# An adaLN transformer block: the kernel's head rearranged, and twelve products of the identity ahead of the first projections

## The edit

The stored parts now lie by part, dimension and head, and the rows of a stack are interleaved, so that a stack is loaded by three DMAs where there were six; for that the columns of the q and k weights are permuted on ScalarE after their load. The modulation's first two vectors are made as columns at once, where they were made as rows and transposed. GpSimd's clearing of the first value rows moves ahead of the norm, its other constants behind it, and the ones of the stacks go from VectorE to GpSimd. The statistics of the norm are issued without a wait between each pair. The modulation's store and broadcast (which leave out two vectors now) go behind the second unit's stacks, and the first expert's weights and the null rows go from the second unit to the fourth. TensorE runs ten products of the identity with itself repeated four times after the transposes of the condition, and two after the first transposes of the normed rows; they write bank st[2], which is not read before a later product starts it anew.

```diff
-Q_PART = (0, 0, 0, 1, 1, 2)
-K_PART = (0, 1, 2, 0, 1, 0)
+
+
+
+PART_AT = ((0, 1, 2), (2, 1, 0))
+RUNS = ((3, (0, 0), slice(0, KS, 2)), (2, (0, 1), slice(1, 64, 2)), (1, (0, 2), slice(65, KS, 2)))
 STACKS = 3
...
     "value_sum": ((0.214, 0.232), (0.175, 0.098)),
-    "constants": (None, None, None, (-0.539, 0.064)),
-    "ones": (None, None, None, (0.164, 1.16)),
+    "constants": (None, None, None, (-0.5, -0.5)),
     "modulation": (None, None, (-0.038, 0.48), None),
-    "mods_out": (None, None, (0.939, 1.497), None),
+    "mods_out": (None, None, (1.3, 1.3), None),
     "route_1": ((-0.72, -0.7), (-0.69, -0.4), (-0.38, -0.35), (-0.3, -0.1), (-0.1, 0.1)),
...
             spread(s, "constants", [("constants", 1)])
-            spread(s, "ones", [("ones", n) for n in range(STACKS)])
         if s == -2:
             spread(s, "modulation", [("modulation",)])
...
-        split_dram = nc.dram_tensor("split_dram", [UNITS, 2, P, 3, T], BF16)
+        split_dram = nc.dram_tensor("split_dram", [UNITS, 2, 3, HD, HU, T], BF16)
         max_dram = nc.dram_tensor("max_dram", [UNITS, HU, 3, T], BF16)
-        mod_dram = nc.dram_tensor("mod_dram", [B, 5 * D], F32)
+        mod_dram = nc.dram_tensor("mod_dram", [B, 3 * D], F32)
         gb_dram = nc.dram_tensor("gb_dram", [B, D], F32)
         routed_dram = nc.dram_tensor("routed_dram", [HS_ROWS, ROW], F32)
         sum_dram = nc.dram_tensor("sum_dram", [N + P, D], F32)
...
         wmod_sb = probs_all[:, 0:DK * 6 * D].rearrange("p (j n) -> p j n", j=DK)
+        wqk_rows = z_all[0][:, 0:2 * DK * D].rearrange("p (w j n) -> p w j n", w=2, j=DK)
...
             sp.dma_start(wmod_sb[:, :, 0:512], wmod_cols[:, :, 0:512]).then_inc(wmod_loaded[0], 16)
             for n, w in enumerate((wq, wk)):
-                sp.dma_start(wqk_sb[:, n], w.rearrange("(j p) n -> p j n", p=P)).then_inc(attn_w_loaded, 16)
+                sp.dma_start(wqk_rows[:, n], w.rearrange("(j p) n -> p j n", p=P)).then_inc(qk_loaded, 16)
             sp.dma_start(wv_sb, wv.rearrange("(j p) n -> p j n", p=P)).then_inc(attn_w_loaded, 16)
             sp.dma_start(wo_sb[:, :, :], wo.rearrange("(j p) n -> p j n", p=P)).then_inc(attn_w_loaded, 16)
             sp.dma_start(gate_sb[:, :, :], gate_w.rearrange("(j p) n -> p j n", p=P)).then_inc(attn_w_loaded, 16)
...
@@ -514,10 +518,6 @@
             early = 0
             for key in STEPS:
-                if key == ("constants", 1):
-                    sp.wait_ge(pool_const, NULL_MADE)
-                    sp.dma_start(routed_dram[NULL_ROW:NULL_ROW + P, :], null_rows[:, :]).then_inc(null_stored, 16)
-                    sp.dma_start(sum_dram[N:N + P, :], null_rows[:, 0:D]).then_inc(x1_stored, 16)
                 if key[0] == "weights":
                     e = key[1]
                     if e in (1, 2, 3):
...
@@ -538,17 +538,18 @@
                 if key[0] == "mods_out":
                     sp.wait_ge(mod_ready, 1)
-                    sp.dma_start(mod_dram[:, :], mod_rows[:, 0:5 * D]).then_inc(mod_stored, 16)
+                    sp.dma_start(mod_dram[:, :], mod_rows[:, 2 * D:5 * D]).then_inc(mod_stored, 16)
                     sp.dma_start(gb_dram[:, :], mod_rows[:, 5 * D:6 * D]).then_inc(gb_stored, 16)
                     sp.wait_ge(mod_stored, 16)
                     for n, half in enumerate((mods_early, mods_late[:, :, :, :])):
                         sp.dma_start(half.rearrange("p b m d -> p b (m d)"),
-                                     mod_dram[2 * n:2 * n + 2, 2 * D:5 * D].partition_broadcast(P)).then_inc(mods_loaded, 16)
+                                     mod_dram[2 * n:2 * n + 2, :].partition_broadcast(P)).then_inc(mods_loaded, 16)
                 if key[0] == "split":
                     _, u, w = key
                     sp.wait_ge(low_ready, 2 * u + w + 1)
-                    sp.dma_start(split_dram[u, w], parts[w]).then_inc(parts_stored[w], 16)
+                    sp.dma_start(split_dram[u, w].rearrange("a d h t -> (d h) a t"),
+                                 parts[w]).then_inc(parts_stored[w], 16)
                     if w == 1:
                         for v in range(2):
@@ -557,13 +558,16 @@
                                 sp.wait_ge(st_filled, 2 * SLOTS * (u - STACKS + 1))
                             stack = (q_stack, k_stack)[v][u % STACKS]
-                            for g in range(NTERMS):
-                                part = (Q_PART, K_PART)[v][g]
-                                src = split_dram[u, v, :, part, :].rearrange("(h d) t -> d h t", d=HD)
-                                sp.dma_start(stack[g * HD:(g + 1) * HD, :, :], src).then_inc(stack_loaded[u % STACKS], 16)
-                    if early < EARLY and u == 1 and w == 1:
+                            for n, first, rows in RUNS:
+                                src = split_dram[u, v, first[v]:first[v] + n]
+                                sp.dma_start(stack[rows, :, :],
+                                             src.rearrange("a d h t -> (a d) h t")).then_inc(stack_loaded[u % STACKS], 16)
+                    if early < EARLY and u == 3 and w == 1:
                         load_weights(early, first_w_loaded)
                         early += 1
+                        sp.wait_ge(pool_const, NULL_MADE)
+                        sp.dma_start(routed_dram[NULL_ROW:NULL_ROW + P, :], null_rows[:, :]).then_inc(null_stored, 16)
+                        sp.dma_start(sum_dram[N:N + P, :], null_rows[:, 0:D]).then_inc(x1_stored, 16)
                 if key[0] == "h2_cols" and key[1] % TT == TT - 1:
                     b = key[1] // TT
...
@@ -632,19 +636,18 @@
                                      pattern=[[-1, P]], channel_multiplier=1))
             made(CAUSAL_MADE)
+            own(pool.memset(v_rows[0], 0.0))
+            const(pool.memset(v_rows[0][:, :, :, HD:HD + 1], 1.0))
+            made(V0_MADE)
+            pool.memset(k_stack[0][96:128, :, :].bitcast(F32), TWO_ONES).then_inc(ones_made, 1)
+            pool.wait_ge(ones_made, 1)
+
             def early_constants():
-                own(pool.memset(v_rows[0], 0.0))
-                const(pool.memset(v_rows[0][:, :, :, HD:HD + 1], 1.0))
-                made(V0_MADE)
+                pool.wait_ge(xn_ready, TT)
                 own(pool.memset(null_rows[:, :], 0.0))
                 const(pool.iota(null_rows[:, TOKEN:TOKEN + 1].bitcast(I32), pattern=[[0, 1]], base=N,
                                 channel_multiplier=1))
                 made(NULL_MADE)
-
-            def late_constants():
-                own(pool.memset(v_rows[1], 0.0))
-                const(pool.memset(v_rows[1][:, :, :, HD:HD + 1], 1.0))
-                made(V1_MADE)
                 own(pool.memset(earlier[:, :], 1.0))
                 const(pool.affine_select(out=earlier[:, :], in_=earlier[:, :], compare_op=ALU.is_gt, fill=0.0, base=0,
@@ -659,8 +662,15 @@
                 const(pool.iota(tile_no[:, :], pattern=[[1, MIDDLE]], base=0, channel_multiplier=0,
                                 allow_small_or_imprecise_dtypes=True))
                 const(pool.memset(before[:, 0, :], 0.0))
+
+            def late_constants():
+                pool.wait_ge(low_ready, 2)
+                for i in range(1, STACKS):
+                    pool.memset(k_stack[i][96:128, :, :].bitcast(F32), TWO_ONES).then_inc(ones_made, 1)
+                    pool.wait_ge(ones_made, i + 1)
+                own(pool.memset(v_rows[1], 0.0))
+                const(pool.memset(v_rows[1][:, :, :, HD:HD + 1], 1.0))
                 made(CONSTS)
-
             def gather_gb(k):
...
                 elif kind == "split":
                     _, u, w = key
                     n = 2 * u + w
                     pool.wait_ge(mid_ready, n + 1)
-                    pool.tensor_tensor(parts[w][:, 2, :], rest[w], parts[w][:, 1, :], ALU.subtract).then_inc(low_ready, 1)
+                    pool.tensor_tensor(parts[w][:, PART_AT[w][2], :], rest[w], parts[w][:, PART_AT[w][1], :], ALU.subtract).then_inc(low_ready, 1)
                 elif kind == "constants":
                     (early_constants, late_constants)[key[1]]()
                 elif kind == "max_split":
...
@@ -755,6 +765,12 @@
             act.wait_ge(setup_dve, 1)
             act.activation(c_exp[:, :, :], c_cols[:, :, :], ACT.Exp, scale=-1.0).then_inc(c_step, 1)
+            act.wait_ge(qk_loaded, 32)
+            for n in range(2):
+                act.activation(wqk_sb[:, n].rearrange("p j (a d h) -> p (j a) d h", a=2, d=HD),
+                               wqk_rows[:, n].rearrange("p j (a h d) -> p (j a) d h", a=2, d=HD),
+                               ACT.Copy).then_inc(qk_turned, 1)
+
             def silu(k):
                 act.wait_ge(gate_mm, k + 1)
                 act.activation(silu_sb, mx[0][:, :], ACT.Silu).then_inc(silu_done, 1)
...
                         act.wait_ge(parts_stored[w], 16 * u)
-                    act.activation(parts[w][:, 0, :], misc[:, :], ACT.Copy,
```

(65 more changed lines are left out.)

## The computation

```python
mod = (silu(c) @ wmod).reshape(B, 6, 1, -1)
sa, ca, ga, sb, cb, gb = mod[:, 0], ..., mod[:, 5]
ga, gb = sign(ga) * maximum(abs(ga), 0.25), sign(gb) * maximum(abs(gb), 0.25)
h = layernorm(x) * (1 + ca) + sa
x = x + ga * (causal_softmax(q(h) @ k(h).T / sqrt(hd)) @ v(h)) @ Wo.T
h = layernorm(x) * (1 + cb) + sb
p = softmax(h @ gate_w)              # the two largest weigh their experts
x = x + gb * sum_top2(p[e] * ((silu(h @ w1[e]) * (h @ w3[e])) @ w2[e]))
```

## The kernel as it stood

| what | value |
|---|---|
| time, median of 3 runs | 559.5 us (558.39 to 560.04) |
| the profiled execution's own time | 556.5 us |
| its span | 554.7 us |
| TensorE busy | 488.7 us (88%) |
| VectorE, ScalarE, GpSimd busy | 286.7, 253.2, 212.5 us |
| mean granted TensorE clock | 0.934 of full |
| chain that ended last | PE 62%, DMA 12%, DVE 9%, issue 8% |

### Profiler output for the unedited kernel

The page is one execution under the profiler, slowest core; times in us unless marked ns, Lnnn a source line. Parts: engine busy times, 40 slices in busy tenths (PEclk is TensorE's granted clock), DMA queues, the critical chain, the costliest instruction groups (busy, mean ns, idle before and its releaser), DMA issues.

```text
span 554.7 us, 10086 instructions
## 1 busy us (share of the span) xinstructions
PE 488.7 (88%) x3514; PEld 352.9 (64%) x3514; DVE 286.7 (52%) x701; ACT 253.2 (46%) x413; POOL 212.5 (38%) x235
## 2 busy tenths in 40 slices
PE   3959697999899898989986899699999999999991
PEld 1432353456464464535542789589999999999981
DVE  4458664875678856777744444852222222323230
ACT  1330153775367554665676256334444444444420
POOL 3420010221342156516426473465444445255522
PEclk9785597999999999989999899989999999999996
DMA  8399645632819056575975333544434343654321
GB/s 288 111 162 218 156 107 65 137 44 76 96 62 152 5 131 118 111 107 194 340 258 207 92 78 59 144 97 86 77 68 77 68 76 68 187 88 84 65 38 19
DMA packets 48194, 64.00 MB, mean 115 GB/s; under 512 B 5380, under 2 KB 38348, under 8 KB 48112
## 3 DMA queue, kind: packets, MB, share of 16 engines
q1 hardware_dynamic: 39120, 48.88, 36.6%
q0 software_dynamic: 9024, 14.47, 14.7%
HBM read 44.05 MB, written 21.39 MB: 118 GB/s over the span
## 4 chain that ended last, share of the span: by engine, by line
PE 62%; DMA 12%; DVE 9%; issue 8%; SPq 3%; POOL 3%; ACT 2%; POOLq 0%; ACTq 0%; DVEq 0%
PE mx L895 25%; PE st L905 11%; DMA arena<-split_dram 6%; PE pv L1010 5%; PE mx L966 4%; PE st L993 3%; SPq L563 3%; DMA split_dram<-arena 3%; PE misc L945 2%; PE mx L970 2%; PE misc L1032 2%; DVE row_max L1291 2%; PE st L887 2%; PE misc L1044 1%; PE st L997 1%
## 5 line engine op out<-in xcount | busy, mean ns | idle before, releaser
L895 PE MATMUL mx<-arena 128*128 128x128 f32 x1248 | 155.3, 279 | 6.2 <-DVE arena L1197 6.2
L895 PEld LDWEIGHTS mx<-arena 128*128 128x128 f32 x1248 | 151.1, 195 | 9.0 <-DVE arena L1197 7.3
L1291 DVE TENSOR_REDUCE row_max<-mx 128x1 f32<-128x512 f32 (+3 forms) x176 | 108.8, 638 | 45.2 <-PE mx L970 43.5
L811 ACT ACTIVATE arena<-st 128x512 f32<-128x512 f32 (+1 forms) x176 | 92.7, 555 | 58.8 <-PE st L997 56.3
L844 ACT ACTIVATE arena<-arena 128x2048 f32 x37 | 70.7, 1911 | 52.3 <-PE mx L895 52.3
L966 PE MATMUL mx<-arena 96*128 96x128 bf16 (+3 forms) x256 | 70.1, 332 | 22.4 <-DMA arena<-split_dram 18.2
L1203 DVE TENSOR_TENSOR arena<-arena,mx 128x512 f32<-128x512 f32 x39 | 26.8, 688 | 113.3 <-PE mx L895 113.3
L905 PE MATMUL st<-arena 128*128 x312 | 74.1, 380 | 1.6 <-DVE arena L1219 0.9
L966 PEld LDWEIGHTS mx<-arena 96*128 96x128 bf16 x256 | 22.8, 104 | 64.4 <-DVE row_max L1291 27.2
L993 PE MATMUL st<-arena 99*128 99x512 bf16 (+3 forms) x256 | 63.2, 306 | 0.5 <-ACT arena L811 0.3
L684 POOL DMA_INDIRECT sum_dram<-arena x25 | 39.7, 1590 | 62.1 <-DVE arena L1219 58.0
(11 more groups left out here) (188 smaller groups left out, 529.7 us busy)
## 6 DMA issues: line engine op xcount, KB each, us to landing
arena<-split_dram SPq DMA_DIRECT2D x96, 128.0 KB, 5.9
arena<-w SPq DMA_DIRECT2D x24, 512.0 KB, 9.1
split_dram<-arena SPq DMA_DIRECT2D x16, 384.0 KB, 2.3
arena<-routed_dram SPq DMA_DIRECT2D x39, 129.5 KB, 2.1
arena<-x SPq DMA_DIRECT2D x3, 512.0 KB, 8.2
arena<-wmod SPq DMA_DIRECT2D x3, 512.0 KB, 6.4
sum_dram<-arena SPq DMA_DIRECT2D x3, 512.0 KB, 8.3
routed_dram<-null_rows SPq DMA_DIRECT2D x9, 129.5 KB, 2.7
```

The source lines that it names most:

```text
L811: act.activation(probs[k][:, h0:h0 + nh, :], src, ACT.Exp).then_inc(exp_done, 1)
L895: ins = pe.matmul(bank[:, i * P:(i + 1) * P], up_w[k % 2][:, which, j, i * P:(i + 1) * P], xg_cols[:, j, :], start=(i == 0 and j == 0), st ...
L1291: dve.tensor_reduce(row_max[:, u % 2, i, h0:h0 + nh], mx[f % 2][:, 0:nh * w].rearrange("p (h s) -> p h s", h=nh), AX_X, ALU.max).then_inc( ...
```

## Expected

The prediction took the head to be bound by a chain from projections through split, store and stack loads to first maxima; 11 + 3.5 + 4 + 2.5 = 21 us saved gave 538 us, 529 to 547 in 8 of 10 cases.

## Timing with the edit

The edit saved 4.6% of the run time.

The changed kernel takes 534.5 us (533.01 to 535.3), the kernel before 559.8 us beside it: ratio 0.9544, 95% interval 0.951 to 0.9578, or 25.2 us less. The profiled execution took 534.33 us with a span of 532.6, which is 22.1 us less than the span before.

A forecast was written before the change was run, and what follows sets the result against it.

The forecast's parts named there:

- the one for the clock: Maxima between the stretches of the second and third unit: a granted clock above 0.50 gives 2 to 3 us.
- The head up to the first store: Head: shorter norm, no modulation transposes and faster projections let the first store leave about 5 us earlier.
- the 2 us claimed for the clock: Projections in the head: extra products raise the clock beforehand, some 2 us of the first store's 5 us.
- First maxima 11 us earlier: Head: about 5 us up to the first store plus 5 to 6 us at the stacks, together about 11 us.
- GpSimd's moved work as a way to a slower kernel: Before the second unit's split: moved clearings and smaller store pieces could delay stacks, ending near 563 us; slower had chance 0.03.
- Fewer issues and larger pieces: First stacks: six larger issues replace twelve taking 5.54 us, TensorE's 5.51 us idle shrinks; 5 to 6 us gained.
- Second and third unit: After the first maxima: 3 to 4 us at the second unit, 4 us of idle removed at the third.
- Nothing after the head: After the head: TensorE nearly full, so almost all of the 21 us reaches the end; no further gain counted.
- The modulation's store moved behind the stacks: Second unit: modulation's store and the unit's own store no longer stand in a row; 3 to 4 us more.

## Review

### Why the prediction was right

**The main cause.** Of the 25.2 us, 17.5 to 19.8 us are the new transport of the stacks. Taken back alone the kernel took 552.0 us; put alone into the kernel before, that took 539.9 us for 559.5. What matters most in it is which rows of the stack one load writes. Six loads per stack that each write a block of 16 neighbouring rows took 550.9 us; the same six loads, each writing every second row of 32, took 538.8 us. The first land 6.0 us after their issue (median), the second 2.8 us, and the DMA engines move 131 and 216 GB/s meanwhile. Neither the old order in DRAM with the spread rows (538.0 us) nor pieces of 1 KB (537.2 us) brings the loss back. The other 5.4 us belong to the remaining edits; the products and the queue's order show nothing by themselves, and the shorter norm, the modulation made as columns and GpSimd's moved work were not taken back one by one.

**The total** was forecast at 538 us by a sum of 21 us, and came out at 534.5. The direction and the chain (store, issue, load, first maxima) were right. The terms up to the first maxima were too large, the one for the clock did not come, and a gain that the sum set at nothing made up for them: that the total came within 4 us is in part luck.

- *The head up to the first store, 5 us forecast.* Measured 3.4 us (24.32 to 20.91). The norm came as forecast (1.38 us for 2.91). The products were to warm TensorE for the projections, 3.5 us where the kernel before needed 5.65; these took 4.51. The products did raise the clock, as the modulation's products behind them took 1.92 us and without them 3.54, but TensorE then idled 2.87 us, and the clock was back at 0.50 for the transposes. The 2.04 us of ScalarE that permute the weights end last on that path, and the prediction had not counted them; they cost little there, since VectorE's columns of the modulation were ready only 0.43 us before. Of the 2 us claimed for the clock 0.7 are there at the first store (20.91 us with the twelve products, 21.57 without) and none at the end, where the kernel without them took 534.06 us.
- *First maxima 11 us earlier.* Measured 7.5 us. Between the first store and the first maxima 4.1 us went where 5 to 6 were forecast. The loads do land earlier, but a new wait ends last, with the loads close behind it: VectorE's row operations on the modulation, in part slowed beside GpSimd's filling of the ones (0.97 us for one that alone took 0.28), hold the next batch's transposes, which stand before the maxima in TensorE's order. The prediction had named GpSimd's moved work as a way to a slower kernel; it cost something (1.7 us over three such operations), far too little to turn the result.
- *Fewer issues and larger pieces as the reason that TensorE's wait for the stacks shrinks.* As the main reason this failed. With six loads per stack instead of three, each writing every second row, the twelve issues of a unit took even longer than before (7.54 us for 5.54), and yet TensorE waited only 2.1 us for stacks and the kernel took 538.8 us; the size of pieces made no difference that can be measured. It was the landing, not the issue, that the transport shortened. Some 4 us may still belong to the issues: three kernels with six such loads took 538.0 to 539.7 us, which the runs cannot clearly tell from 534.5.
- *Second and third unit.* Forecast 18.5 us earlier by the third unit without the clock's term, measured 15.5 us. What is missing is missing at the first maxima: the second and third unit were to add 7.5 us and added 8.0. The third unit's idle time did go, as forecast.
- *2 to 3 us from a higher clock in the first unit's maxima.* Did not come: the granted clock there is 0.50 as before.
- *Nothing after the head.* The prediction had the gain of the head reach the end and nothing more. Here it missed 7.4 us on the good side (22.9 us won at the last exponential, less 15.5 us at the third unit). The head's slow loads were those of every unit, and before they were on the chain in the fifth and seventh unit as well, with 8.39 and 8.64 us. The page of the profile before showed it, with a median of 5.9 us to landing over all 96 loads, not only those of the head.
- *The modulation's store moved behind the stacks, as the reason for the second unit's 3 to 4 us.* With SyncE's queue back in the old order, the modulation's store ahead of the second unit's last store, the kernel took 536.0 us, which the runs cannot tell from the changed kernel. SyncE's wait for the modulation's store was long with the slow stack loads before it, 5.4 us, and 1.9 us with the new transport alone in the kernel before.

That a block of 16 rows fills slowly fits the Trainium skill, page "SBUF — State Buffer", section "Door 1: The DMA port swizzle": by it the rate depends on how many of 16 ports the partitions of a transfer reach, and its map gives 4 ports for 16 neighbouring partitions of such a block and 8 for every second one of 32. The runs agree in direction (131 for 216 GB/s, 6.0 for 2.8 us to landing); the page's 104 GB/s, for a transfer of 1 MiB to 16 partitions, is lower than the 131 GB/s seen here, where several loads to different blocks are in flight at once. No run here shows a port itself.

### What to carry to other kernels

When loads of equal size land late while the DMA engines read as busy, look at the rows that each one writes: spreading a load over twice the span of partitions, at the same number of bytes, was worth 12 to 14 us here, and it only needs the same order of rows on both sides of the product. One changed index in the loads of the old transport, without the permuted weights, the new order in DRAM or fewer loads, took the changed kernel with the old transport from 552.0 to 538.0 us. A transfer that is slow in the head is slow in every unit; ask the chain for its other appearances before summing. And products that warm TensorE help what stands right behind them (1.92 us for 3.54 here); behind a wait of 2.9 us the granted clock was at 0.50 again, and the kernel was no faster.

### What the runs showed of the hardware

- Twelve loads of 128 KB in a row, each into 16 neighbouring partitions, landed in 6.0 us (median) and moved 131 GB/s with the DMA engines at a busy share of 1.04; each into every second of 32 partitions, they landed in 2.8 us and moved 216 GB/s at 0.74.
- An operation of VectorE on 128x8 values took 1.41 us instead of 0.17 beside a GpSimd clearing of 1.80 us, and ended when that did (4.64 and 4.61 us). The Trainium skill, page "SBUF — State Buffer", section "SBUF: two separate sides", describes a port pair that GpSimd and, in some of its operations, VectorE lock for a whole instruction while the other waits; this row agrees.
- The granted clock of a first stretch can mislead: without the twelve products it reads 1.00 from 10.1 to 13.6 us, with them 0.50 from 11 to 14 us, and the eight transposes there took 1.94 us in both, as against 1.25 and 1.26 us for eight alike some 20 us later.
